# A graph network whose ScalarE fetches more source rows in two of its four layers, with gates in two steps

### Which function is being tuned?

```python
h = relu(layernorm(x));  h[0] = mask_embed
for i in range(3):                                   # layers one to three (L = 0, 1, 2)
    agg = segment_sum(h[src], dst) / deg
    z = batchnorm(agg @ Wl[i] + b[i] + h @ Wr[i])
    h = (relu(z) if i != 2 else z) + h
x = x + h
h = relu(layernorm(x))
msgs = where(rel == r, edge_nn(h[src], W_rel[r], b_rel[r]), msgs)   # r = 0, 1: made per node
agg = segment_sum(msgs, dst)                         # layer four (L = 3)
i, f, g, o = split(agg @ W_ih.T + b_ih + b_hh, 4)
hn = sigmoid(o) * tanh(sigmoid(i) * tanh(g))
y = relu(relu(hn @ W1.T + b1) @ W2.T + b2) @ W3.T + b3
return x + y
```

### What was edited?

The counts of rows that ScalarE fetches in a tile are written as `OWN_ROWS`, one number for each place among its activations: 8 and 24 in layer two (the same 32), 12, 8 and 8 in layer three (28 instead of 24), 12, 4 and 8 in layer four (24 instead of 16). Row offsets are loaded up to 16 at a time instead of 8. By the kernel's own rules ScalarE then fetches 11, 9 and 8 chunks in layers two to four (before 11, 8 and 5). In layer four a new semaphore lets ScalarE begin the four gates of pB before the two of pC are computed; the bias matmul of W3 is issued ahead of the wait for its input; and in the last tile of layer four seven matmuls on data that nobody reads are added, six before W1 and one before W2.

```diff
@@ -44,22 +44,22 @@
 ROWS_EVERY, ROWS_FROM = 44, 70
 ROW_CHUNKS = list(range(ROWS_FROM, CHUNKS, ROWS_EVERY))
 NRC = len(ROW_CHUNKS)
-OWN_BLOCKS = {1: (1, 3), 2: (2, 1), 3: (1, 1)}
+OWN_ROWS = {1: (8, 24), 2: (12, 8, 8), 3: (12, 4, 8)}
 OWN_SLOTS = {1: 4, 2: 2, 3: 2}
 OWN_SEMS = 4
-BLOCK = 8
+LOAD = 16
 
 
 def own_last(L, m):
-    return ((m + 1) * P // BLOCK - 1) // sum(OWN_BLOCKS[L])
+    return ((m + 1) * P - 1) // sum(OWN_ROWS[L])
 
 
 def own_begin(L, m):
-    return m * P // BLOCK // sum(OWN_BLOCKS[L])
+    return m * P // sum(OWN_ROWS[L])
 
 
 def own_chunks(L):
-    every = ceil(P / BLOCK / sum(OWN_BLOCKS[L]) * PER_TILE)
+    every = ceil(P / sum(OWN_ROWS[L]) * PER_TILE)
     for c0 in range(every, CHUNKS):
         cs = list(range(c0, CHUNKS - J - 12, every))
         if all(s_high(own_last(L, m) + 2) + J <= c and c not in ROW_CHUNKS for m, c in enumerate(cs)):
@@ -164,8 +164,8 @@
     return max(t for t in range(TILES) if s_low(t) <= c)
 
 
-OWN_EVERY = {i: own_chunks(i)[0] for i in OWN_BLOCKS}
-OWN_CHUNKS = {i: own_chunks(i)[1] for i in OWN_BLOCKS}
+OWN_EVERY = {i: own_chunks(i)[0] for i in OWN_ROWS}
+OWN_CHUNKS = {i: own_chunks(i)[1] for i in OWN_ROWS}
 
 
 def by_rows(L):
@@ -386,6 +386,7 @@
         s_tr = sem("s_tr")
         s_trc = sem("s_trc")
         s_z = sem("s_z")
+        s_zin = sem("s_zin")
         s_add = sem("s_add")
         s_new = sem("s_new")
         s_xt = [sem(f"s_xt{q}") for q in range(2)]
@@ -506,6 +507,8 @@
                 for m in range(2):
                     i = pe.matmul(o, wih[:, m, g * P:(g + 1) * P], tT[:, q, m, :],
                                   start=(m == 0), stop=(m == 1))
+                if c == 3:
+                    i.then_inc(s_zin, 1)
             i.then_inc(s_z, 1)
 
         def pe_w1(pe, t):
@@ -519,9 +522,9 @@
             pe.matmul(pD[:, P:P + TN], w2[:, :], z12[:, 0, :], start=True, stop=True).then_inc(s_w2, 1)
 
         def pe_w3(pe, t):
+            pe.matmul(pE[0:TN, 0:D], ones[0:1, 0:TN], b3r[0:1, :], start=True, stop=False)
             pe.wait_ge(s_w2c, t + 1)
-            pe.matmul(pE[0:TN, 0:D], z12[:, 1, :], w3[:, :], start=True, stop=False)
-            pe.matmul(pE[0:TN, 0:D], ones[0:1, 0:TN], b3r[0:1, :], start=False, stop=True).then_inc(s_w3, 1)
+            pe.matmul(pE[0:TN, 0:D], z12[:, 1, :], w3[:, :], start=False, stop=True).then_inc(s_w3, 1)
 
 
         def act_turned(a, L, k, q):
@@ -554,10 +557,12 @@
                 .then_inc(s_y2c, 1)
 
         def act_gates(a, k, t):
-            a.wait_ge(s_z, k + 1)
+            a.wait_ge(s_zin, t + 1)
             for c, (g, f) in enumerate(((0, ACT.Sigmoid), (1, ACT.Sigmoid), (4, ACT.Tanh),
                                         (5, ACT.Tanh), (6, ACT.Sigmoid), (7, ACT.Sigmoid))):
                 p = pB[:, c * TN:(c + 1) * TN] if c < 4 else pC[:, (c - 4) * TN:(c - 3) * TN]
+                if c == 4:
+                    a.wait_ge(s_z, k + 1)
                 i = a.activation(gate[:, c, :], p, f, bias=bihc[:, 0, g:g + 1])
             i.then_inc(s_gatec, 1)
             a.wait_ge(s_cell, t + 1)
@@ -837,37 +842,29 @@
                         unit_root(u + 1)
                     unit_rows(u)
 
-            def own_rows(L, t, u0, u1):
+            def own_rows(L, t, place):
+                if L not in OWN_CHUNKS:
+                    return
                 nodes, table = (N, (x, H[1], H[2])[L]) if L < LAYERS else (2 * N, MSG)
                 flat = table.rearrange("(a n) d -> a (n d)", a=1).bitcast(U8)
-                for u in range(u0, u1):
-                    at = (t * sum(OWN_BLOCKS[L]) + u) * BLOCK
+                at = t * sum(OWN_ROWS[L]) + sum(OWN_ROWS[L][:place])
+                end = min(at + OWN_ROWS[L][place], P * len(OWN_CHUNKS[L]))
+                if t == 0 and place == 0:
+                    all_stored(a, L)
+                while at < end:
                     m, p0 = at // P, at % P
-                    if m >= len(OWN_CHUNKS[L]):
-                        return
+                    n = min(end - at, P - p0, LOAD)
+                    at += n
                     at0 = own_at[L][m % OWN_SLOTS[L]]
                     if p0 == 0 and m >= OWN_SLOTS[L]:
                         a.wait_ge(s_agg, L * TILES + last_reader(OWN_CHUNKS[L][m - OWN_SLOTS[L]]) + 1)
                     _, rows = nc.values_load_multi_w_load_instructions(
-                        sidx_own[L][m:m + 1, L // LAYERS, p0:p0 + BLOCK], engines=(mybir.EngineType.Activation,),
+                        sidx_own[L][m:m + 1, L // LAYERS, p0:p0 + n], engines=(mybir.EngineType.Activation,),
                         min_val=0, max_val=(nodes - 1) * 4 * D,
                         skip_runtime_bounds_check_because="the indices of the edges' sources")
-                    for e in range(BLOCK):
+                    for e in range(n):
                         a.dma_start(scr[p0 + e:p0 + e + 1, at0:at0 + D].bitcast(U8),
                                     flat[:, bass.ds(rows[e], 4 * D)]).then_inc(s_own[m % OWN_SEMS], 16)
-
-            def rows_in_wait(L, t):
-                if L in OWN_CHUNKS:
-                    if t == 0:
-                        all_stored(a, L)
-                    own_rows(L, t, 0, 1)
-
-            def rows_behind(L, t):
-                if L in OWN_CHUNKS:
-                    own_rows(L, t, OWN_BLOCKS[L][0], sum(OWN_BLOCKS[L]))
-
-            def rows_between(L, t):
-                own_rows(L, t, 1, OWN_BLOCKS[L][0])
 
             general = flag_of(a)
             a.wait_ge(s_sidx, 5)
@@ -894,7 +891,7 @@
                                 a.dma_start(xt[0:TN, u, :], x[u * TN:(u + 1) * TN, :]).then_inc(s_xt[u], 16)
                         ready(a, s_z, k - 1)
                         act_turned(a, L, k, q)
-                        rows_in_wait(L, t)
+                        own_rows(L, t, 0)
                         if L == 0 and t + 1 < STEPS:
                             norm_rows(t + 1)
                         if L == 0 and late_group(t - 2 * LSTEP) == len(LGROUPS) - 1:
@@ -912,10 +909,10 @@
                             act_norm(a, t, q, hs(t))
                             ready(a, s_y1, t)
                             act_turned_h(a, t)
-                            rows_between(L, t)
+                            own_rows(L, t, 1)
                             ready(a, s_y2, t)
                             act_y1(a, t)
-                            rows_behind(L, t)
+                            own_rows(L, t, 2)
                             if t + 2 < TILES:
                                 a.wait_ge(s_add, t + 1)
                                 a.dma_start(xt[0:TN, t % 2, :], x[(t + 2) * TN:(t + 3) * TN, :])\
@@ -1453,6 +1451,9 @@
                         if L == LAYERS - 1 and t == 0:
                             pe.wait_ge(s_late, N_LATE)
                     for j, stage in stages(L, TILES - 1).items():
+                        if L == LAYERS:
+                            for _ in range({9: 6, 11: 1}.get(j, 0)):
+                                pe.matmul(pA[:, 256:512], ident[:, :], wih[:, 0, 0:D], start=True, stop=True)
                         stage()
             with pe.If(general > 0):
                 pe.sem_inc(g_sum, 1)
```

### What does the profiler show before the change?

How to read it: one execution, slowest core, us unless ns; L and a number is a source line. 1 busy time by engine, 2 the same in 40 slices (tenths; PEclk the granted TensorE clock), 3 DMA queues, 4 the chain that set the end, 5 groups by cost and what they waited for, 6 DMA issues and landing times.

```text
span 3830.1 us, 66912 instructions
## 1 busy us (share of the span) xinstructions
PE 2985.6 (78%) x12911; PEld 2238.1 (58%) x12911; DVE 1367.9 (36%) x3894; ACT 887.4 (23%) x2117; POOL 2876.9 (75%) x3052
## 2 busy tenths in 40 slices
PE   3667676666787777787788888989998878788787
PEld 2455565555565555555566666666666656566565
DVE  7787777767211211111122222222221222222221
ACT  4665555555100000000011111111111111111111
POOL 7777777777777777777777777777777777777775
PEclk7888888888878888888899999999998998999999
DMA  8444334444444444444444444444443444444443
GB/s 205 115 115 116 115 116 115 115 115 116 131 118 118 117 117 117 116 118 118 117 123 130 130 129 130 130 130 130 133 127 115 117 116 116 116 115 117 115 115 93
DMA packets 223352, 465.04 MB, mean 121 GB/s; under 512 B 70907, under 2 KB 119026, under 8 KB 222944
## 3 DMA queue, kind: packets, MB, share of 16 engines
q0 software_dynamic: 145728, 398.13, 36.3%
q10 hardware_dynamic: 50234, 44.73, 3.9%
q1 hardware_dynamic: 26982, 17.85, 1.9%
HBM read 428.44 MB, written 32.00 MB: 120 GB/s over the span
## 4 chain that ended last, share of the span: by engine, by line
POOL 72%; issue 23%; PE 2%; ACTq 1%; DVE 0%; DMA 0%; ACT 0%; POOLq 0%; DVEq 0%
POOL both L714 72%; PE ps L1439 1%; ACTq L856 1%; PE pB L474 1%; ACTq L891 0%; ACTq L851 0%; DMA both<-msg_dram,idx 0%; PE pB L475 0%; DVE ust L1123 0%; PE pB L507 0%; DMA idx_first<-in_src_dram 0%; PE ps L1406 0%; PE pA L467 0%; ACT tT L530 0%; ACT both L561 0%
## 5 line engine op out<-in xcount | busy, mean ns | idle before, releaser
L1439 PE MATMUL ps<-both,onehot 128*125 x7200 | 2017.8, 423 | 455.3 <-DMA both<-h_dram,idx 233.1
L1439 PEld LDWEIGHTS ps<-both,onehot 128*125 128x125 f32 x7200 | 1385.8, 206 | 923.4 <-issue 735.3
L714 POOL DMA_INDIRECT both<-h_dram,idx x1453 | 1373.7, 945 | 443.1 <-issue 442.5
L714 POOL DMA_INDIRECT both<-in_x_dram,idx x757 | 717.1, 947 | 230.8 <-issue 230.8
L714 POOL DMA_INDIRECT both<-msg_dram,idx x731 | 692.8, 948 | 223.0 <-issue 222.7
L1105 DVE SCALAR_TENSOR_TENSOR onehot<-dstf,bound,pI 128x2250 f32<-128x2250 f32 x200 | 511.6, 2558 | 41.8 <-issue 41.8
L530 ACT COPY tT<-pA 128x500 f32<-128x500 f32 (+1 forms) x200 | 104.0, 520 | 1479.0 <-PE pA L467 1199.4
L828 ACT ACTIVATE both<-both,usc 128x256 f32<-128x256 f32 x782 | 401.9, 588 | 28.7 <-DVE usc L1144 28.3
L585 DVE TENSOR_SCALAR aggn<-ps,rdeg 125x256 f32<-125x256 f32 x150 | 72.6, 484 | 808.5 <-PE ps L1439 806.8
L1123 DVE BATCH_NORM_STATS2 ust<-both 128x6 f32<-128x256 f32 x782 | 280.0, 412 | 148.4 <-DMA both<-in_x_dram,idx 98.9
L467 PE MATMUL pA<-ident,aggn 125*128 125x125 f32 x400 | 93.7, 323 | 273.6 <-DVE aggn L585 272.8
(11 more groups left out here) (172 smaller groups left out, 2103.4 us busy)
## 6 DMA issues: line engine op xcount, KB each, us to landing
both<-h_dram SPq DMA_DIRECT2D x4352, 1.0 KB
both<-h_dram ACTq DMA_DIRECT2D x2432, 1.0 KB
both<-in_x_dram SPq DMA_DIRECT2D x2176, 1.0 KB
both<-msg_dram SPq DMA_DIRECT2D x2176, 1.0 KB
both<-h_dram,idx POOLq DMA_INDIRECT x1453, 3.1
both<-in_x_dram,idx POOLq DMA_INDIRECT x757, 3.0
both<-msg_dram,idx POOLq DMA_INDIRECT x731, 3.7
h_dram<-Hs ACTq DMA_DIRECT2D x100, 112.0 KB
```

Of the source, the lines that this page charges most:

```text
L714: g.indirect_dma_start(ring[:, at:at + D], None, table, bass.IndirectOffsetOnAxis(idx[:, c:c + 1], 0))\
L1439: i = pe.matmul(ps[q][0:TN, 0:n], onehot[:, q, j, :], both[:, bass.ds(offs[j], n)], start=(j == 0 and (L == 0 or t >= HEADS)), stop=(j == ...
```

### What were the times without the change?

| what | value |
|---|---|
| time, median of three runs | 3834.51 us |
| the profiled execution: its time, its span | 3832.05 us, 3830.1 us |
| TensorE matmul busy | 2985.6 us (78%) |
| GpSimd busy | 2876.9 us (75%) |
| VectorE busy | 1367.9 us (36%) |
| ScalarE busy | 887.4 us (23%) |
| mean granted clock of TensorE | 0.899 of full speed |
| chain that ended last, by engine | POOL 72%, issue 23%, PE 2%, ACTq 1% |
| chain that ended last, first line | POOL both L714 72% |

### Faster or slower?

Change in run time: -0.17%.

The changed kernel takes 3826.08 us (median of 22 runs, 3824.87 to 3828.79) against 3833.44 us before (22 runs, 3830.8 to 3835.28). The ratio is 0.9983 with a 95% interval of 0.9977 to 0.9989, so it is faster by 4 to 9 us; the medians differ by 7.4 us. The profiled executions lie closer together than the medians: 3832.05 us before and 3828.43 us after, with spans of 3830.1 and 3825.3 us. The time is longer than the span, and not by the same amount: 1.9 us before and 3.1 us after in these two executions.

What follows compares the result with a forecast made beforehand. GpSimd's fetch stream, one each 1.25 us, was taken as the bound, with a serial tail behind it. The terms 5.0 + 1.0 + 1.2 + 0.6 - 0.3 + 1.0 gave 8.5 us less, so 3826.0 us, range 3822.5 to 3830.5 us.

Steps and rivals of the forecast that it cites:

- a serial tail behind the last fetch: Behind the last fetch, gates wait 1.06 us for the pC matmuls and W3's bias matmul costs 1.21 us; both mostly recoverable.
- The bound: GpSimd's fetches in layers three and four run one each 1.25 us without a gap, released only by the one before.
- Four fetches for 5.0 us: One chunk in layer three and three in layer four move to ScalarE, each shortening the span by 1.25 us.
- ScalarE's added rows would make the gates late: Twelve rows take 4.1 us; gates come up to 1.9 us late against what is possible, but TensorE should catch up.
- The rival, 3843 us: Gate delay of 0.8 us a tile over 43 tiles, 34 us, half holding fetches back; slower by over 0.2%: chance 0.04.
- The gates in two steps: Last tile: starting gates before the pC matmuls are done gives back about 1.0 us of 1.06 us.
- the tile before it: Last but one tile: the same gates precede the last sums in TensorE's order, so 1.0 us should come back.
- The bias matmul ahead of its wait: Tail: W3's bias matmul costs 1.21 us behind the last product, nothing ahead of the wait; counted as 1.2 us.
- the faster W2 and W3: Tail: added matmuls before W1 may keep the clock up, making matmuls of W2 and W3 faster by 0.6 us.
- the added matmuls' delay: Tail: 0.3 us taken off the gain for delay from the added matmuls, which fill part of 3.30 us before W1.

Runs made afterwards that it cites:

- the rows alone: Kernel before with ScalarE fetching 28 and 24 rows a tile in layers three and four, layer four's order otherwise as before; 3830.67 us, ratio 0.9991.
- the rows alone with PSUM operands: Kernel before with ScalarE's 28 and 24 rows in layers three and four and one input of layer four's VectorE multiplications in PSUM; 3825.65 us, ratio 0.9981.
- the changes of order alone: Changed kernel with layers three and four back at 24 and 16 rows a tile; two-step gates, early bias matmul and added matmuls kept; 3829.25 us, ratio 0.9988.

### Why was the prediction near in its sum and off in some of its terms?

The main cause of the measured 7.4 us is what was forecast: GpSimd's stream of indirect fetches, one each 1.25 us, bounds the kernel, and four of its fetches went to ScalarE, while a serial tail behind the last fetch became shorter. The sum, 8.5 us less and 3826.0 us, met the 3826.08 us, and part of that is luck: it was taken off 3834.51 us, the median of three runs, where 22 runs of the kernel before gave 3833.44 us. The change was worth 7.4 us and not 8.5 us. Its terms did not all hold either, and the misses went opposite ways.

- The bound was right: GpSimd's stream of fetches sets the time. Fifteen fetches given back to it, with one chunk each left to ScalarE in layers three and four, cost 19.4 us, 1.29 us each.
- Four fetches for 5.0 us is the step that missed. The forecast took the length of a fetch as fixed at its 1.25 us cycle. In layer four it is not: VectorE makes two multiplications of SBUF operands for each tile of nodes, and a fetch that starts 0.05 to 0.25 us behind the start of such a multiplication takes up to 1.19 us instead of 0.95 us. The kernel before had 11 such fetches (1.5 us in all), the changed one 24 (3.8 us), so 2.3 us of the 5.0 us went there in the profiled pair. From the first fetch of layer two to the last fetch the pair differs by 2.9 us. The rest of that pair's shortfall, to a last fetch just 1.24 us earlier, is mostly a longer wait for stores at the first layer boundary (5.5 us against 4.1 us) and a start 0.35 us later; that wait ran from 4.1 to 5.5 us over the traces and goes with no version. By the medians the rows alone gave 2.7 us. With one operand of each multiplication in PSUM no fetch of layer four was long, the changed kernel took 3.1 us less (3823.01 us), and the same rows, measured between two kernels that both had that edit, gave 6.5 us by the medians and 4.9 us from the first fetch of layer two to the last fetch. The kernel before took 0.4 us less with the same edit, which is not resolved; from the first fetch of layer two to the last it was 1.8 us. The intervals of such ratios are about 0.1% either way, 3 to 4 us; what carries the cause is the traces, with 92 long fetches, each behind a multiplication, in the five kernels that multiply two SBUF tiles, and none in the three that don't, where 49 fetches start as close behind one.
- This agrees with the Trainium skill, SBUF — State Buffer, section "Who interferes with whom", by which a VectorE instruction with two SBUF inputs contends with a GpSimd instruction that reads SBUF; the fetch reads its index column there. The same section infers that `tensor_tensor` does not hold up descriptor generation for a DMA that GpSimd issues. Here a fetch behind such a multiplication was up to 0.24 us longer, and the measurement decides; which step of the fetch stands, no run shows.
- ScalarE's added rows would make the gates late, but this would not reach the end: right, though the delay was larger than forecast. The gates were to start 0.8 us a tile later than before; measured from the start of the gate matmuls they start 1.5 us later (4.7 us against 3.2 us, mean of 40 tiles). TensorE waited 88 us for the multiplication ahead of W1 and 73 us for ScalarE's copy in 37 tiles of layer four, in place of 83 us for fetches to land. The rival, 3843 us, said that this holds the fetches back; GpSimd's stream waited for TensorE 2.1 us in all, never over 0.3 us at a time.
- The gates in two steps were forecast at 1.0 us in the last tile; from the copied sum to the gates it was 4.59 us before and 3.69 us after, 0.90 us. In the tile before it, forecast at 1.0 us, the path from its gate matmuls to the last copied sum went from 11.78 to 10.89 us, 0.89 us. In the profiled execution this was hidden: the granted clock was 0.79 from 3795 to 3803 us, where it had been 1.00, and four instructions of the sums took 2.06 us instead of 1.12 us.
- The bias matmul ahead of its wait, the faster W2 and W3, and the added matmuls' delay were forecast at 1.5 us together. From the start of the gates to the last addition it was 8.24 us before and 6.25 us after, 1.99 us, 1.64 us of it in W3: its one matmul left took 0.70 us, where the two of before took 1.19 and 1.21 us. Before, W2 and W3 ran at the lower clock, 1.2 GHz (the granted clock was 0.50 of full speed; each instruction took 0.4 and 0.6 us, and about half of that in the tile before); the six added matmuls fill 2.76 us of the 3.30 us gap before W1, and W2 and W3 ran at the higher clock after (1.00). W1 began as soon behind the gates as before (3.23 us against 3.20 us), so the 0.3 us taken off for delay did not arise. W3 ran at the higher clock in the four traces with the added matmuls and at the lower one in the four without; W2 did so too, but for one without them (the rows alone with PSUM operands, 0.49 us).
- Nothing was forecast for the end. From the last addition to the end of the span it was 4.76 us before and 3.62 us after, 1.14 us less, but the measured time did not gain it: the time of the changed kernel lies 3.1 us beyond its span (2.9 to 3.5 us in 22 executions), that of the kernel before 1.9 us (1.9 to 2.2 us in 47 executions). By the spans the change was worth 8.4 us in the median (3823.1 against 3831.5 us, 26 executions before), by the times 7.4 us. What lies beyond the span, no trace shows.

By the medians the rows alone gave 2.7 us where 5.0 us were said, and the changes of order alone 4.2 us where 3.5 us were said; the intervals hold both forecasts. Four things stay open. Whether the rows themselves cause more meetings was not shown: 22 with the rows alone and 15 without them are single executions, and 20 with only one chunk a layer speak against a simple link. An estimate from the traces is that a fetch is lengthened in 0.2 us of its 1.25 us cycle, so that 100 multiplications meet about 16 fetches by chance in any of the kernels; much of the step from 11 before to 24 after may be chance. A pace of TensorE that no longer follows the landing of fetches may spread the multiplications over the fetch cycle; that is argued, not tested. The two kinds of tail work were not tried apart, so the share of the added matmuls rests on the clocks in the traces. And the 1.2 us more beyond the span has no cause that was found.

### What carries over to other kernels?

Where a stream of GpSimd's indirect DMAs is the bound, count each fetch taken off it at its full cycle, but look at the spread of fetch durations by stage, not only at the median: a fetch that meets a VectorE instruction with two SBUF inputs is longer. Placing one of the two operands in PSUM was worth 3.1 us in the changed kernel, as much as two or three of the moved chunks, and 0.4 us, not resolved, in the kernel before. When a forecast comes out right, split the span at a few fixed events before believing its terms, take the time before from many runs, and look whether time and span moved by the same amount.

### What did the runs show of the hardware that was not expected?

- A fetch that starts 0.05 us behind a 0.42 us multiplication of two SBUF tiles takes 1.19 us, one that starts 0.12 us behind it 1.12 us, one at 0.25 us 0.99 us: the two numbers add up to 1.24 us, so the fetch seems to stand until the multiplication is done; that is inferred. With one operand in PSUM the highest of 728 was 0.962 us.
- Some executions have a slower fetch stream all through: in the profiled one of the rows alone (3836.33 us) the mean cycle in layers two and three was 1.2523 and 1.2526 us, in that of the changed kernel 1.2504 and 1.2503 us. Over 1510 fetches that is 3.2 us. The profiled execution of the changes of order alone (3836.05 us) was slow in the same way.
- From the last addition to the end of the span it took 3.6 to 4.0 us in the four traces with the changes of order and 4.7 to 4.8 us in the four without, though the last stores are the same. Why was not tried.
- Time and span do not differ by a constant: by 1.8 to 2.3 us in every execution of the kernel before, of the changes of order alone, of one chunk each and of the kernel before with PSUM operands, by 2.9 to 3.5 us in every one of the changed kernel, with and without PSUM operands, and by either in those of the rows alone. Why was not tried.
